# Eight exponentials instead of four made ahead of ScalarE's silu in a selective-scan kernel

## The chip, the cores and the metric

The kernel runs on one core of a Trainium2 chip. The metric is the device time in microseconds of one execution, the median of several. The core has five engines that work through their own instruction streams and meet at semaphores: TensorE (PE), VectorE (DVE), ScalarE (ACT), GpSimd (POOL) and SyncE (SP, which here only issues transfers).

## What is computed

A block with a selective scan (Mamba), followed by a small feed-forward part with one of eight experts per batch. The part that the change touches is this recurrence, for 4 batches of 1024 tokens, 512 channels and 16 states:

```
xs    = silu(conv(xs));   xp = xs @ x_proj_w;   dr, Bm, Cm = split(xp)
delta = softplus(dr @ dt_proj_w + dt_proj_b)
deltaA  = exp(delta * A)            # per token, channel, state
deltaBu = delta * Bm * u            # u = xs
h = deltaA * h + deltaBu;   y = sum_n h * C;   y = (y + u * D) * silu(res)
```

Everything is float32. The output of the whole block has the shape of its input, 4 x 1024 x 256.

## The kernel before

**Tiling.** The tokens are cut into NSEC = 8 sections of TL = 512 tokens, numbered S = 0 to 7 here. Channels lie on the 128 partitions in KI = 4 groups (`dt`), and each section runs over the NS = 16 states (`n`). A slot `i = 16 S + n` is one state of one section, and a position `pos = 4 n + dt`, 0 to 63, one channel group of it. Each engine's program is written out by hand, position by position.

**Work of one position.** ACT makes deltaA as one exponential of 128x512 (L669). DVE runs the recurrence as one scan of 128x512 over deltaA and the product in `h` (L927), and then mostly one multiply-add of a turned piece of `h` into `y` (L937, `add_tile`). POOL makes the products `delta*u*B` for the next slot in two halves (L553, `product`, at pos%4 = 0 and 2) and scales one piece by C (L562, `scale_tile`, z). PE turns `h` by the identity (L1127, `turn`) into two PSUM banks pH, and z into pY (L1135). A product for slot i+1 overwrites the `h` of slot i-2 and so waits until PE has turned all of that one (`s_hT`).

**Where deltaA goes.** Normally into one of two PSUM banks pA, position by position, so that the exponential of a position waits for the scan two positions earlier. An exception are the four positions 42 to 45 (AHEAD = 42): their exponentials are issued together at position 41, into SBUF tiles `hn` and `hnT` that are idle there. Behind them, at position 41, ACT runs `silu_x` (L761) and `silu_g` (L764), one activation of 128x2048 each, with table loads, and from section 2 on a gelu (L822). The last section, S = 7, has no such exception.

**The next section's preparation.** PRE_POS places it among the positions of the current one. At 41 and 42 DVE does a layer norm for the section after next (L973, L979, L911, L916), after which POOL takes the statistics (`ln2_rs`, L577 to L582, position 45). At 43 to 46 PE multiplies xs by w_x (L1231, `dr` and `bc`), which needs `silu_x`. `dr_out` (ACT L770) copies into `hn` at position 45 and waits for the scans out of `hn`. PE's `dt0` to `dt3` (L1250) follow at 47 to 51, and ACT's `dt0_out` to `dt3_out` (L787, L791) write `du` and `delta` of the next section, group by group, at 48, 50, 51 and 52. `softplus0` and `softplus1` (L798, L800) are at 51 and 53; POOL's `delta0`, `du0`, `delta1`, `du1` (L595, L599) at 53 to 56. `du` and `delta` hold two sections each, picked by the section's parity. POOL's `w_out` and `w_o` (L606, L611) stand at 48 and 51 of even sections.

## Time and profile before

| | |
|---|---|
| median of 3 runs | 1223.36 us (1222.09 to 1223.95) |
| the profiled execution's own time | 1221.81 us |
| its span in the trace | 1220.0 us |
| busy: DVE / POOL / PE / ACT | 1033.3 / 939.6 / 928.8 / 704.1 us |
| granted TensorE clock, mean | 0.894 |

A section takes some 135 us (silu_x starts at 154.3, 278.6, 412.4, 545.2, 688.4, 821.4 and 964.7 us in sections 0 to 6). All engines but ACT are busy three quarters of the time or more, so the time is set by a chain that changes from one engine to another, and a delay or a gain has to be read at its own place.

### The profile page before, as it was taken

The numbers are of one execution on the slowest core, as the hardware profiler recorded it, in microseconds if no ns is written. First come the engines' busy times: TensorE is split into PE (matmuls) and PEld (weight loads), VectorE is DVE, ScalarE is ACT, GpSimd is POOL, SyncE is SP. The second block draws the span as 40 slices with busy tenths as digits, with TensorE's granted clock in tenths as the row PEclk, the third lists the DMA queues.
The fourth block names the chain that finished last, engine by engine and source line by source line (L and its number), as shares of the span: only waits on it lengthen the run. The fifth ranks groups of instructions, "written<-read, shape, count | busy, mean of one in ns | idle before, by whom it ended". The sixth has DMA issues, their size and how long they took to land.

```text
span 1220.0 us, 13985 instructions
## 1 busy us (share of the span) xinstructions
PE 928.8 (76%) x4280; PEld 625.9 (51%) x4280; DVE 1033.3 (85%) x1306; ACT 704.1 (58%) x1148; POOL 939.6 (77%) x578
## 2 busy tenths in 40 slices
PE   4857875787577777989697777979687877567788
PEld 1334434543454465655563456645564456456666
DVE  2689988999999989998999889998989879969710
ACT  1525674457555676667645676567755666436352
POOL 5079979997998698897978698896978789758300
PEclk9978986998799899999899898999899898768899
DMA  5112210221033313131133303131132302321010
GB/s 146 33 52 91 78 45 32 89 78 45 25 122 106 103 32 116 51 115 32 44 113 97 111 33 102 55 119 39 44 112 57 121 32 104 120 70 35 1 44 35
DMA packets 64828, 87.79 MB, mean 72 GB/s; under 512 B 15723, under 2 KB 52591, under 8 KB 63727
## 3 DMA queue, kind: packets, MB, share of 16 engines
q1 hardware_dynamic: 61570, 86.89, 22.2%
q8 instruction: 35, 0.57, 0.2%
q10 hardware_dynamic: 3184, 0.02, 0.2%
q14 instruction: 39, 0.31, 0.1%
HBM read 70.80 MB, written 16.09 MB: 71 GB/s over the span
## 4 chain that ended last, share of the span: by engine, by line
PE 34%; DVE 21%; POOL 20%; issue 17%; ACT 7%; DMA 1%; ACTq 1%; DVEq 0%; POOLq 0%; SPq 0%
POOL h L553 9%; DVE h L927 7%; DVE y L937 6%; PE pH L1127 6%; PE pq L1295 4%; PE pp L1213 4%; POOL z L562 4%; PE pp L1231 3%; POOL delta L595 3%; PE pq L1282 2%; DVE hm L973 2%; PE pp L1200 2%; PE pY L1135 2%; PE pA L1282 1%; POOL du L599 1%
## 5 line engine op out<-in xcount | busy, mean ns | idle before, releaser
L553 POOL TENSOR_TENSOR h<-du,b_bc 128x1024 f32<-128x1024 f32 x256 | 604.0, 2372 | 121.9 <-PE pH L1127 79.7
L669 ACT ACTIVATE pA<-delta,A_c 128x512 f32<-128x512 f32 x484 | 332.0, 691 | 275.2 <-DVE h L927 273.4
L1127 PE MATMUL pH<-ident,h 128*128 128x128 f32 x1536 | 257.4, 298 | 115.2 <-DVE y L937 84.0
L927 DVE TENSOR_TENSOR_SCAN h<-pA,carry,h 128x512 f32<-128x512 f32 x244 | 307.1, 1273 | 17.5 <-ACT pA L669 17.3
L927 DVE TENSOR_TENSOR_SCAN h<-pA,h 128x512 f32<-128x512 f32 x240 | 288.3, 1213 | 36.6 <-ACT pA L669 31.8
L937 DVE SCALAR_TENSOR_TENSOR y<-pH,C_t,y 128x512 f32<-128x512 f32 x384 | 280.5, 731 | 32.1 <-PE pH L1127 31.4
L1127 PEld LDWEIGHTS pH<-ident,h 128*128 128x128 f32 x1536 | 197.1, 153 | 195.4 <-DVE y L937 122.4
L562 POOL TENSOR_TENSOR z<-h,c_bc 128x512 f32<-128x512 f32 x128 | 169.0, 1320 | 6.9 <-DVE h L927 6.9
L1200 PE MATMUL pp<-hnT,w_in 128*128 128x512 f32 x248 | 125.0, 602 | 7.2 <-ACT hnT L718 3.7
L1135 PE MATMUL pY<-ident,z 128*128 128x128 f32 x512 | 86.6, 296 | 47.0 <-POOL z L562 46.9
L1213 PE MATMUL pp<-xpre,diag_w 128*128 128x512 f32 x224 | 114.7, 627 | 0.0
L1135 PEld LDWEIGHTS pY<-ident,z 128*128 128x128 f32 x512 | 66.7, 152 | 85.5 <-POOL z L562 62.8
L1231 PE MATMUL pp<-xs,w_x 128*128 128x512 f32 (+1 forms) x120 | 71.0, 736 | 22.3 <-ACT xs L761 22.3
L1295 PE MATMUL pq<-g,w 128*128 128x256 f32 x192 | 58.0, 434 | 2.1 <-ACT g L822 2.1
L1282 PE MATMUL pq<-h2T,w 128*128 128x256 f32 x176 | 48.7, 402 | 10.3 <-issue 6.9
L1333 PE MATMUL pq<-w_out,yg_c 128*128 128x256 f32 x192 | 51.4, 397 | 5.5 <-DVE x L1046 5.5
L1213 PEld LDWEIGHTS pp<-xpre,diag_w 128*128 128x128 f32 x224 | 39.8, 202 | 25.4 <-issue 25.4
L1200 PEld LDWEIGHTS pp<-hnT,w_in 128*128 128x128 f32 x248 | 40.3, 193 | 22.7 <-issue 12.8
L1231 PEld LDWEIGHTS pp<-xs,w_x 128*128 128x128 f32 (+1 forms) x120 | 22.2, 202 | 56.7 <-issue 55.2
L1295 PEld LDWEIGHTS pq<-g,w 128*128 128x128 f32 x192 | 37.9, 215 | 18.2 <-issue 10.8
L1282 PEld LDWEIGHTS pq<-h2T,w 128*128 128x128 f32 x176 | 33.4, 201 | 26.1 <-issue 10.5
L1333 PEld LDWEIGHTS pq<-w_out,yg_c 128*128 128x128 f32 x192 | 36.2, 200 | 19.3 <-issue 16.0
(210 smaller groups left out, 1236.3 us busy)
## 6 DMA issues: line engine op xcount, KB each, us to landing
b_bc<-brow_d SPq DMA_DIRECT2D x64, 512.0 KB, 3.7
c_bc<-crow_d SPq DMA_DIRECT2D x64, 128.0 KB, 4.1
yg_d<-yg_s SPq DMA_DIRECT2D x7, 1024.0 KB, 4.3
yg_c<-yg_d SPq DMA_DIRECT2D x12, 512.0 KB, 5.9
w<-in_L_ffn_W SPq DMA_DIRECT2D x8, 512.0 KB, 3.7
x_t<-in_L_attn_x SPq DMA_DIRECT2D x7, 512.0 KB, 4.1
hx_d<-x_t SPq DMA_DIRECT2D x7, 512.0 KB, 2.9
hx_c<-hx_d SPq DMA_DIRECT2D x12, 256.0 KB, 6.0
```

The lines of the kernel that those rows point to most:

```text
L553: gp.tensor_tensor(h[:, i % HB, two, :], du[:, S % 2, two, :], b_bc[:, i // 2 % 2, i % 2:i % 2 + 1, :].to_broadcast((P, 2, TL)), ALU.mult) ...
L562: gp.tensor_tensor(z[:, j % ZB, :, :], h[:, j % HB, :, LA * P:], c_bc[:, j // 2 % 2, j % 2:j % 2 + 1, :].to_broadcast((P, KI, P)), ALU.mul ...
L669: nc.scalar.activation(exp_place(i, dt), delta[:, S % 2, dt, :], ACT.Exp, scale=A_c[:, dt, n:n + 1]).then_inc(s_dA, 1)
L927: nc.vector.tensor_tensor_scan(h[:, i % HB, dt, :], exp_place(i, dt), h[:, i % HB, dt, :], first, ALU.mult, ALU.add).then_inc(s_scan, 1)
L937: nc.vector.scalar_tensor_tensor(y[:, S % 2, lt, :], pH[(NV * j + lt) % 2][:, :], C_t[:, S % 2, lt, n:n + 1], y[:, S % 2, lt, :], ALU.mult ...
L1127: last = nc.tensor.transpose(pH[(NV * j + lt) % 2][:, dt * P:(dt + 1) * P], h[:, j % HB, dt, lt * P:(lt + 1) * P], ident[:, :])
L1135: last = nc.tensor.matmul(pY[:, dt * P:(dt + 1) * P], z[:, j % ZB, dt, :], ident[:, :], start=False, stop=(j % NS == NS - 1), is_transpose ...
L1200: last = nc.tensor.matmul(bank_of(k, name)[:, :], w_in[:, kd, part + kk * P:part + (kk + 1) * P], hnT[:, kd, :], start=(kd == 0), stop=(kd ...
L1213: last = nc.tensor.matmul(bank_of(k, name)[:, :], diag_w[:, kk, tap, :], xpre[:, kk, tap:tap + TL], start=(tap == 0), stop=(tap == KC - 1))
L1231: last = nc.tensor.matmul(bank_of(k, name)[0:rows, :], w_x[:, kk, cols], xs[:, kk, :], start=(kk == 0), stop=(kk == KI - 1))
L1282: last = nc.tensor.matmul(bk(step[:3])[:, (kk % 2) * CH:(kk % 2 + 1) * CH], w_1[:, kd, kk * P:(kk + 1) * P], w.h2T[:, kd, :], start=(kd == ...
L1295: last = nc.tensor.matmul(bk("down")[:, kd * CH:(kd + 1) * CH], w_2[:, kk, kd * P:(kd + 1) * P], w.g[:, kk, :], start=(kk == 0), stop=(kk ...
```

## The change

ACT makes eight exponentials ahead of the silu, those of positions 42 to 49. The first four go where they went. Those of positions 46 and 47 go into `du`, and those of 48 and 49 into `delta`: both into the half that belongs to the next section, channel groups 2 and 3. Since `dt2_out` and `dt3_out` later write these places, they get a wait for the scan of position 49. The change is made in every section but the last.

```diff
-        AHEAD = 42
+        AHEAD, NAHEAD = 42, 8
         def exp_place(i, dt):
             S, e = i // NS, KI * (i % NS) + dt - AHEAD
-            if S == NSEC - 1 or not 0 <= e < 4:
+            if S == NSEC - 1 or not 0 <= e < NAHEAD:
                 return pA[dt % 2][:, :]
+            if e >= 4:
+                return (du if e < 6 else delta)[:, (S + 1) % 2, 2 + e % 2, :]
             return (hn if e < 2 else hnT)[:, :, :].rearrange("p a c -> p (a c)")[:, e % 2 * TL:(e % 2 + 1) * TL]
...
-                if S == NSEC - 1 or not 0 <= e < 4:
+                if S == NSEC - 1 or not 0 <= e < NAHEAD:
                     wait(act, s_scan, KI * i + dt - 1)
+                elif e >= 4:
+                    wait(act, s_dbu, 2 * NS * S)
...
-                        for e in range(4):
+                        for e in range(NAHEAD):
                             exp(i // NS * NS + (AHEAD + e) // KI, (AHEAD + e) % KI)
...
                     wait(act, s_dbu, 2 * NS * (k - 1))
+                    if kk >= 2:
+                        wait(act, s_scan, 64 * (k - 1) + AHEAD + NAHEAD if k > 0 else 0)
```

The same in the instruction streams, in section 2. In the changed kernel the line numbers are 5 to 7 higher. First ACT around its silu, before and then changed (`xs` and `sres` are the two silus, `g` the gelu):

```order
L669 ACTIVATE hn<-delta,A_c 128x512 x2
L669 ACTIVATE hnT<-delta,A_c 128x512 x2
L682 COPY carry<-h 128x4
L761 ACT_TABLE_LOAD
L761 ACTIVATE xs<-xs 128x2048
L764 ACTIVATE sres<-sres 128x2048
L822 ACT_TABLE_LOAD
L822 ACTIVATE g<-g 128x1024
L658 ACT_TABLE_LOAD
```

```order
L674 ACTIVATE hn<-delta,A_c 128x512 x2
L674 ACTIVATE hnT<-delta,A_c 128x512 x2
L674 ACTIVATE du<-delta,A_c 128x512 x2
L674 ACTIVATE delta<-delta,A_c 128x512 x2
L687 COPY carry<-h 128x4
L766 ACT_TABLE_LOAD
L766 ACTIVATE xs<-xs 128x2048
L769 ACTIVATE sres<-sres 128x2048
```

Four exponentials have moved ahead of the table load and `silu_x`. Then ACT behind the silu, from `dr_out` on, before and changed:

```order
L770 COPY hn<-pp0 128x512
L669 ACTIVATE pA0<-delta,A_c 128x512
L669 ACTIVATE pA1<-delta,A_c 128x512
L773 COPY hn<-pp1 32x512
L669 ACTIVATE pA0<-delta,A_c 128x512
L787 ACTIVATE du<-pp0,dtb_c 128x512
L791 ACTIVATE delta<-pp0,dtb_c 128x512
L669 ACTIVATE pA1<-delta,A_c 128x512
```

```order
L775 COPY hn<-pp0 128x512
L778 COPY hn<-pp1 32x512
L794 ACTIVATE du<-pp0,dtb_c 128x512
L798 ACTIVATE delta<-pp0,dtb_c 128x512
L687 COPY carry<-h 128x4
L782 COPY C_t<-pp1 128x64
L836 ACTIVATE h2T<-pq,b2_c 128x256 x2
L674 ACTIVATE pA0<-delta,A_c 128x512
```

No exponential stands among these copies until that of position 50. Last DVE, whose order is unchanged, but not what its scans (L927, in the changed kernel L934) read; from position 43's multiply-add, before and changed:

```order
L937 SCALAR_TENSOR_TENSOR y<-pH1,C_t,y 128x512
L927 SCALAR_TENSOR_TENSOR h<-hnT,h 128x512 x2
L937 SCALAR_TENSOR_TENSOR y<-pH0,C_t,y 128x512
L927 SCALAR_TENSOR_TENSOR h<-pA0,h 128x512
L937 SCALAR_TENSOR_TENSOR y<-pH1,C_t,y 128x512
L927 SCALAR_TENSOR_TENSOR h<-pA1,h 128x512
L937 SCALAR_TENSOR_TENSOR y<-pH0,C_t,y 128x512
L927 SCALAR_TENSOR_TENSOR h<-pA0,h 128x512
L927 SCALAR_TENSOR_TENSOR h<-pA1,h 128x512
```

```order
L944 SCALAR_TENSOR_TENSOR y<-pH1,C_t,y 128x512
L934 SCALAR_TENSOR_TENSOR h<-hnT,h 128x512 x2
L944 SCALAR_TENSOR_TENSOR y<-pH0,C_t,y 128x512
L934 SCALAR_TENSOR_TENSOR h<-du,h 128x512
L944 SCALAR_TENSOR_TENSOR y<-pH1,C_t,y 128x512
L934 SCALAR_TENSOR_TENSOR h<-du,h 128x512
L944 SCALAR_TENSOR_TENSOR y<-pH0,C_t,y 128x512
L934 SCALAR_TENSOR_TENSOR h<-delta,h 128x512 x2
```

Four scans per section read deltaA from SBUF (`du`, `delta`) instead of PSUM (pA).

## Rows read from the trace of the kernel before

**Rows 1.** The page: busy time of each engine, then the chain by engine and line.

```profile
PE 928.8 (76%) x4280; PEld 625.9 (51%) x4280; DVE 1033.3 (85%) x1306; ACT 704.1 (58%) x1148; POOL 939.6 (77%) x578
...
PE 34%; DVE 21%; POOL 20%; issue 17%; ACT 7%; DMA 1%; ACTq 1%; DVEq 0%; POOLq 0%; SPq 0%
```

**Rows 2.** Timeline of ACT, section 2: start, us, engine, line, operation, [idle before].

```profile
408.44 1.32 ACT L669 ACTIVATE hn<-delta,A_c 128x512 f32<-128x512 f32 x2
409.66 1.33 ACT L669 ACTIVATE hnT<-delta,A_c 128x512 f32<-128x512 f32 x2
...
412.39 1.91 ACT L761 ACTIVATE xs<-xs 128x2048 f32<-128x2048 f32 x1
```

**Rows 3.** Timeline of DVE, section 2, positions 47 to 62.

```profile
428.68 0.75 DVE L937 SCALAR_TENSOR_TENSOR y<-pH,C_t,y 128x512 f32<-128x512 f32 x1 [0.98 <-PE pH L1127]
...
431.42 1.22 DVE L927 TENSOR_TENSOR_SCAN h<-pA,h 128x512 f32<-128x512 f32 x1 [0.86 <-ACT pA L669]
...
439.24 1.22 DVE L927 TENSOR_TENSOR_SCAN h<-pA,h 128x512 f32<-128x512 f32 x1 [1.94 <-ACT pA L669]
...
459.44 1.22 DVE L927 TENSOR_TENSOR_SCAN h<-pA,h 128x512 f32<-128x512 f32 x1 [0.60 <-POOL h L553]
```

**Rows 4.** One line's instructions: DVE's scans, duration in ns as min/median/max.

```profile
L927 DVE TENSOR_TENSOR_SCAN h<-pA,h x240: 1187/1215/1225, 64.4 to 1012.2; 128x512 f32<-128x512 f32 x120
L927 DVE TENSOR_TENSOR_SCAN h<-hn,h x8: 1192/1220/2670, 158.4 to 965.3; 128x512 f32<-128x512 f32 x8
L927 DVE TENSOR_TENSOR_SCAN h<-hnT,h x8: 1196/1215/3303, 163.7 to 970.3; 128x512 f32<-128x512 f32 x8
```

**Rows 5.** Timeline of DVE, section 6, positions 42 to 45.

```profile
962.65 2.12 DVE L927 TENSOR_TENSOR_SCAN h<-hn,h 128x512 f32<-128x512 f32 x1
...
965.33 2.67 DVE L927 TENSOR_TENSOR_SCAN h<-hn,h 128x512 f32<-128x512 f32 x1
...
968.56 5.09 DVE L927 TENSOR_TENSOR_SCAN h<-hnT,h 128x512 f32<-128x512 f32 x2
```

**Rows 6.** Timeline of POOL, section 6, the same stretch and the next product.

```profile
963.64 3.27 POOL L553 TENSOR_TENSOR h<-du,b_bc 128x1024 f32<-128x1024 f32 x1
...
969.30 3.27 POOL L553 TENSOR_TENSOR h<-du,b_bc 128x1024 f32<-128x1024 f32 x1
972.53 3.27 POOL L606 TENSOR_TENSOR w_out<-w_out,post_row 128x1024 f32<-128x1024 f32 x1
980.22 2.35 POOL L553 TENSOR_TENSOR h<-du,b_bc 128x1024 f32<-128x1024 f32 x1 [4.43 <-issue]
```

**Rows 7.** Timeline of POOL, section 2, before and from the statistics on.

```profile
420.24 1.02 POOL L577 TENSOR_TENSOR rs_p<-mv_p,eps_c 128x4 f32<-128x4 f32 x1 [6.37 <-DVE mv_p L916]
...
427.50 2.36 POOL L606 TENSOR_TENSOR w_out<-w_out,post_row 128x1024 f32<-128x1024 f32 x1
```

**Rows 8.** POOL by windows: stretch, its length, busy (instructions), clock, DMA. Sections 0 to 3, 6.

```profile
167.03:196.30 29.27, 29.19 (x16) 0.88 0.07 25
292.96:318.70 25.74, 25.66 (x13) 0.94 0.09 28
425.19:454.50 29.31, 29.23 (x16) 0.96 0.11 34
558.93:587.70 28.77, 25.79 (x14) 0.96 0.11 34
...
972.53:1005.50 32.97, 27.91 (x15) 0.99 0.09 30
```

**Rows 9.** Timeline of POOL, section 3: its two waits in the stretch.

```profile
562.40 2.37 POOL L553 TENSOR_TENSOR h<-du,b_bc 128x1024 f32<-128x1024 f32 x1 [1.12 <-PE pH L1127]
...
570.10 2.37 POOL L553 TENSOR_TENSOR h<-du,b_bc 128x1024 f32<-128x1024 f32 x1 [1.78 <-PE pH L1127]
```

**Rows 10.** Timeline of PE, section 2: the product by w_x, the turn behind it.

```profile
414.45 5.47 PE L1231 MATMUL pp<-xs,w_x 128*128 128x512 f32 x8 [3.32 <-ACT xs L761]
...
421.33 0.66 PE L1127 MATMUL pH<-ident,h 128*128 128x128 f32 x4 [0.97 <-DVE h L927]
```

**Rows 11.** Timeline of PE, section 6: the same product, and the turn directly behind it.

```profile
966.76 5.79 PE L1231 MATMUL pp<-xs,w_x 128*128 128x512 f32 x8 [3.32 <-ACT xs L761]
```

More of the change, by code:

```diff
@@ L686, in scan_part @@
                     at = KI * (i % NS) + p - AHEAD
-                    if i // NS == NSEC - 1 or not 0 <= at < 4:
+                    if i // NS == NSEC - 1 or not 0 <= at < NAHEAD:
                         exp(i, p)
                     if i // NS < NSEC - 1 and at == -1:
-                        for e in range(4):
+                        for e in range(NAHEAD):
                             exp(i // NS * NS + (AHEAD + e) // KI, (AHEAD + e) % KI)
```

## The prediction

> **What bounds the kernel now.** I first read the page. DVE is busy 85% of the span, POOL 77%, PE 76%, ACT only 58%, and the chain that ended last is spread over PE, DVE and POOL, with ACT at 7% [rows 1]. So ACT's own time is not what the kernel is short of; what counts is when it delivers and what it holds back. I then read the timelines of all engines around the silu in each of the seven sections that change.
>
> Section 2 shows the pattern. ACT makes four exponentials, loads a table and starts silu_x at 412.39 [rows 2]. DVE does not wait for ACT meanwhile: it has its layer norm and the four scans made ahead. Its waits come behind: 0.98 us for PE's turn at position 47, 0.86 us for the exponential of position 49 (stuck behind dt0_out), and 1.94 us for that of position 52, behind softplus0 [rows 3]. POOL waits 6.37 us for the layer norm's statistics and takes them up at 420.24 [rows 7]; from there it has no gap until the products of slot 15: 29.23 us busy of 29.31 [rows 8]. That is the end that binds, since DVE waits for POOL's product at 459.44 [rows 3], and the chain of waits runs through POOL's delta, du and products there. Sections 0, 1 and 4 have the same gapless stretch (0 and 1 in [rows 8]; 4 repeats 2). Sections 3 and 5 have two waits of POOL in it, 1.12 and 1.78 us, both for PE's turn [rows 9]. Section 6 has no layer norm: there the end runs from silu_x through PE, which has no slack behind its product by w_x [rows 11], to POOL, idle 4.43 us before a product [rows 6].
>
> **The change part by part.**
>
> *Four exponentials move ahead of the silu.* Their number and size stay. Two take 1.22 us from start to start (408.44 to 409.66 [rows 2]), so four make silu_x, silu_g and the gelu 2.45 us late. Queued behind on PE is the product by w_x, which already waits 3.32 us for silu_x. In section 2 PE has 0.97 us of slack behind it [rows 10], so its turns come some 1.5 us later; in sections 3 and 5 I read 1.65 and 1.52 us of slack in the same place, so some 0.9 us, and in section 6 nothing softens it: 2.4 us. The wait of DVE for the turn of position 47 (0.98 us) grows by as much. It is hidden wherever POOL is later still, which is the next item. An idle PE also works slower for a while: the product takes 5.47 to 5.79 us for 8 matmuls here [rows 10, 11]. A longer idle may add a few tenths of a microsecond; I count it at nothing and keep 1 us per section for the range.
>
> *The waits that go.* The exponentials of 46 to 49 leave the place behind the silu, so the 0.86 us at position 49 goes, and the scans 46 to 49 depend on ACT no more. That is the gain: 0.86 us in each of five sections (2 to 6; sections 0 and 1 have no such wait), and with the 0.22 us that I read behind it at 51 at most 5.2 us in all. The next thing late there is PE, or POOL.
>
> *Four scans read both inputs from SBUF.* This is the term that decides. A scan out of SBUF takes 1.22 us at the median, as out of PSUM (1.215), but its worst cases are 2.67 and 3.30 us [rows 4]. These are the ones of section 6, the only section in which POOL is at work while such scans run: 2.12, 2.67 and 5.09 us for two [rows 5]. In the other six POOL sits in its wait for the statistics just then (6.37 us [rows 7]). The timelines fit a strict turn-taking: the scan issued at 962.65 ends only after the POOL product that ran until 963.6, and POOL's next product, issued at 963.64, takes 3.27 us instead of 2.36 [rows 6]. The same at 969.30 and 972.53. So each meeting costs POOL 3.27 - 2.36 = 0.91 us, and DVE the rest of the POOL instruction that is under way, up to 2.36 us.
>
> The Trainium skill says the same on its page "SBUF — State Buffer", section "Who interferes with whom": a VectorE instruction with two SBUF inputs contends with a GpSimd instruction that reads SBUF, and the later one is blocked until the first is done. It speaks against this change, and by it a scan out of PSUM, which has one SBUF input, would never wait for POOL; the pA rows agree, with a maximum of 1.225 us [rows 4]. By that rule each late scan that finds POOL reading pays, which is the sum below; by the plain median of the `hn` scans the sum would be that of the first rival.
>
> Positions 46 to 49 come at 424.7 to 432.6 in section 2, after POOL has restarted. So each of the four scans now meets POOL. Replayed in section 2: z runs until 425.2, scan 46 behind it; product, scan 47, w_out (at 427.50 before [rows 7]), scan 48, product, scan 49, each waiting for the other. DVE loses about 0.5 + 1.7 + 1.2 + 2.3 = 5.7 us in waits for POOL and gets back the 0.98 and 0.86 us, so scan 50 starts about 4 us late. ACT's exponential 51 waits for scan 49, with dt2_out and softplus0 queued behind it, but this is partly taken up: the 1.94 us wait at position 52 shrinks, and DVE is about 2.7 us late there. POOL is late by 4 x 0.91 = 3.65 us, and has no gap to take that up. So POOL carries the delay: 3.65 us at position 62.
>
> The added waits cost nothing: dt2_out follows the exponential of 51 in ACT's queue, which already waits for the same scan, and the wait on the products of the section before is long met. SP's queue and the transfers are not moved.
>
> **The sum.**
> - Sections 0, 1, 2 and 4, POOL without a gap: 4 x 3.65 = 14.6 us.
> - Sections 3 and 5: POOL has 1.12 + 1.78 = 2.90 us of waits [rows 9] to take up 3.65 us: 0.75, and the turns are a little later: 0.8 each, 1.6 us.
> - Section 6: 2.4 us by PE up to the product of 980.22; scans 46 and 47 then fall into POOL's idle time, 48 and 49 meet it: 2 x 0.91 = 1.8; a gap of 0.55 us that I read before 987.92 is taken up: 3.7 us.
>
> Together 19.9 us on the profiled execution's own 1221.8 us: 1241.7. The median of the runs is 1.5 us above that, so I predict 1243 us, slower by 1.6%.
>
> Bounds of the unknown price: a meeting costs POOL 0.91 us where one was seen; the least is nothing (a scan in a gap, and then the gain of 5.2 us counts), the most a whole scan, 1.22 us: 4 x 4.88 + 2 x 2.0 + 4.3 = 27.8 us, 1251. With 1 us of slower PE in each section 1258. I take 0.91 because three rows show it and nothing about the tiles differs.
>
> **Rivals.**
> - *Nothing collides* (faster). If POOL is done with its instruction whenever a scan comes, or reading `du` and `delta` doesn't block it, only the removed waits are left: -5.2 us, 1218. It decides if POOL is idle in at least most of the 28 scans; against it stand 29.23 of 29.31 us busy [rows 8] and the 3.30 us scan [rows 4]. Chance 5%.
> - *Only the late silu costs.* The collisions vanish in waits that are there anyway, and the 2.45 us come through where PE binds: 2.4 in section 6, 1.5 in 2 and 4, 0.9 in 3 and 5, and 0.4 in 0 and 1, where I read 2.1 us of slack: 8.0, less the gain of 5.2: +3, 1226. Chance 8%, half of it within 0.2%.
> - *DVE is the one that carries it*, not POOL: ACT's exponential 51 is held by scan 49, its queue is not caught up, and DVE stays late by 4 to 6 us in every section: 7 x 5 = 35 us, 1258. For it speaks that DVE is the busiest engine; against it, the idle 1.94 and 1.36 us at 52 and 54, which take it up. Chance 15%.
> - *The change does nothing measurable*, the waits lost and won cancelling within 0.2%, 1223: 4%.
>
> **How the numbers follow.** The forecast has 68%, with its own range of 1234 to 1252. The range that should hold 8 times in 10 reaches down to 1232 and up over the rival in which DVE carries it: 1232 to 1260. About 0.2%, 2.4 us, is what a measurement of this kernel can tell from no change. Faster by more: 5%; within it: 8%; slower by more: 87%.
>
> **What would show it.** In the profile of the changed kernel the scans out of `du` and `delta` should take 1.7 to 3.5 us each in most sections, while those out of `hn` and `hnT` stay as they are; POOL's products next to them 3.2 us instead of 2.36. silu_x should start 2.45 us later after the exponentials of position 41, and PE wait some 5.8 us for it. The stretch of POOL from its statistics to the product of slot 15 should be about 3.7 us longer in sections 0, 1, 2 and 4, and less in 3 and 5. The prediction is wrong if the scans out of `du` stay at 1.2 us, or if they are long but DVE's later waits take the delay up and POOL's stretch keeps its length.

## The result: 15 us slower, and the profile after

| | before | after |
|---|---|---|
| median (4 runs each, side by side) | 1222.72 us | 1238.07 us (1237.1 to 1238.34) |
| profiled execution, its span | 1221.81, 1220.0 us | 1238.14, 1236.3 us |
| granted TensorE clock, mean | 0.894 | 0.885 |

The ratio is 1.0124, 95% interval 1.0108 to 1.014. The prediction was 1243 us (1232 to 1260): the sign and the range hold, and the rise is 15.4 us where some 20 were forecast (19.9 on the profiled execution, where 16.3 came).

The page after, the same two lines as in [rows 1]:

```profile
PE 930.4 (75%) x4280; PEld 629.4 (51%) x4280; DVE 1058.8 (86%) x1306; ACT 703.3 (57%) x1148; POOL 960.7 (78%) x578
...
PE 34%; POOL 22%; DVE 17%; issue 16%; ACT 8%; DMA 2%; ACTq 1%; DVEq 0%; POOLq 0%; SPq 0%
```

The counts of instructions are the same, but POOL is busy 21.1 us longer and DVE 25.5 us longer: instructions have become longer. 21.1 us are 23 times 0.91 us. A count in the traces agrees: of POOL's instructions for `h`, z and w_out, 9 take 0.9 to 1.0 us more than is usual for them before, and 32 after. Share of the chain went from DVE to POOL.

DVE's scans by where deltaA lies (ns, min/median/max), as in [rows 4]. Those with a carry are the odd sections:

```profile
L934 DVE TENSOR_TENSOR_SCAN h<-pA,h x224: 1187/1212/1225, 64.1 to 1027.6; 128x512 f32<-128x512 f32 x112
L934 DVE TENSOR_TENSOR_SCAN h<-hn,h x8: 1190/1209/2123, 158.7 to 977.3; 128x512 f32<-128x512 f32 x8
...
L934 DVE TENSOR_TENSOR_SCAN h<-du,h x8: 1214/1584/2669, 166.8 to 991.6; 128x512 f32<-128x512 f32 x8
L934 DVE TENSOR_TENSOR_SCAN h<-delta,h x8: 1619/2771/3317, 172.2 to 997.7; 128x512 f32<-128x512 f32 x8
...
L934 DVE TENSOR_TENSOR_SCAN h<-du,carry,h x6: 1581/1922/2669, 296.4 to 851.0; 128x512 f32<-128x512 f32 x6
L934 DVE TENSOR_TENSOR_SCAN h<-delta,carry,h x6: 2216/2448/2864, 301.8 to 857.2; 128x512 f32<-128x512 f32 x6
```

A scan out of PSUM never takes longer than 1.225 us without a carry. The same scan out of `du` or `delta` takes up to 3.3 us, and out of `delta` never less than 1.6.

Section 2, the timeline of POOL, as in [rows 7] (start, us, line, operation, [idle before]):

```profile
421.59 2.67 POOL L556 TENSOR_TENSOR h<-du,b_bc 128x1024 f32<-128x1024 f32 x1 [2.32 <-ACT carry L687]
428.12 1.02 POOL L580 TENSOR_TENSOR rs_p<-mv_p,eps_c 128x4 f32<-128x4 f32 x1 [3.87 <-DVE mv_p L923]
...
433.06 3.27 POOL L556 TENSOR_TENSOR h<-du,b_bc 128x1024 f32<-128x1024 f32 x1
436.29 3.27 POOL L609 TENSOR_TENSOR w_out<-w_out,post_row 128x1024 f32<-128x1024 f32 x1
439.51 3.29 POOL L556 TENSOR_TENSOR h<-du,b_bc 128x1024 f32<-128x1024 f32 x1
442.76 2.19 POOL L565 TENSOR_TENSOR z<-h,c_bc 128x512 f32<-128x512 f32 x1
```

And DVE beside it:

```profile
432.60 1.58 DVE L934 TENSOR_TENSOR_SCAN h<-du,h 128x512 f32<-128x512 f32 x1
434.54 0.75 DVE L944 SCALAR_TENSOR_TENSOR y<-pH,C_t,y 128x512 f32<-128x512 f32 x1 [0.36 <-PE pH L1134]
435.21 2.20 DVE L934 TENSOR_TENSOR_SCAN h<-du,h 128x512 f32<-128x512 f32 x1
...
438.54 5.34 DVE L934 TENSOR_TENSOR_SCAN h<-delta,h 128x512 f32<-128x512 f32 x2
...
466.18 2.34 DVE L934 TENSOR_TENSOR_SCAN h<-pA,h 128x512 f32<-128x512 f32 x2 [1.03 <-POOL h L556]
...
470.95 1.22 DVE L934 TENSOR_TENSOR_SCAN h<-pA,h 128x512 f32<-128x512 f32 x1 [0.84 <-POOL h L556]
```

Four POOL instructions in a row are 0.91 to 0.93 us longer each, z among them (2.19 us beside 1.27 at 432.13 in the trace before). The two engines alternate: scan, POOL, scan, POOL. This is what the Trainium skill says on its page "SBUF — State Buffer", section "Who interferes with whom", of a VectorE instruction with two SBUF inputs and a GpSimd instruction that reads SBUF, and the traces bear it out in each direction: the PSUM scans keep their 1.225 us, the others don't. The profile counts the blocked time as busy. DVE waits for POOL's products at positions 60 and 62: 1.03 us at 466.18, where there was no wait before, and 0.84 at 470.95, where it was 0.60 [rows 3]. The stretch of POOL, from its first product to the end of its last, for sections 2, 0 and 3:

```profile
433.06:466.03 32.97, 24.79 (x140) 18.49 (x140) 29.46 (x31) 21.86 (x39) 32.89 (x16) 0.95 0.10 30
167.26:200.17 32.91, 18.74 (x96) 11.93 (x95) 28.16 (x25) 21.14 (x37) 32.83 (x15) 0.84 0.06 22
568.73:598.88 30.15, 24.75 (x140) 18.45 (x140) 27.58 (x29) 19.39 (x32) 28.48 (x13) 1.00 0.09 32
```

(Window, length, busy time of PE, PE's loads, DVE, ACT and POOL with counts, clock, DMA.) The lengths were 29.31, 29.27 and 28.77 us [rows 8]: longer by 3.66 and 3.64 us, which is just the four, and by 1.38 in section 3, where POOL has waits.

ACT's silu and PE's product behind it, in section 2 and then in section 6, as in [rows 2, 10, 11]:

```profile
422.73 1.91 ACT L766 ACTIVATE xs<-xs 128x2048 f32<-128x2048 f32 x1
```

```profile
424.79 5.51 PE L1238 MATMUL pp<-xs,w_x 128*128 128x512 f32 x8 [5.31 <-ACT xs L766]
...
981.17 5.50 PE L1238 MATMUL pp<-xs,w_x 128*128 128x512 f32 x8 [5.77 <-ACT xs L766]
```

Section 2 is 7.89 us late at position 41, so silu_x (before: 412.39) is a further 2.45 us late, as forecast. The product is not slower in these two sections (5.47 and 5.79 us before), and in section 0 it is faster (6.50, now 5.09). In sections 1, 3, 4 and 5 it is slower by 0.34, 0.78, 0.37 and 0.37 us. Section 3, before and after:

```profile
547.22 5.64 PE L1231 MATMUL pp<-xs,w_x 128*128 128x512 f32 x8 [3.17 <-ACT xs L761]
```

```profile
559.50 6.42 PE L1238 MATMUL pp<-xs,w_x 128*128 128x512 f32 x8 [5.62 <-ACT xs L766]
```

The product's time goes with the clock granted while it runs: 5.09 us at 0.72, 5.79 at 0.63, 6.42 at 0.57.

**By section.** The most useful table compares when DVE starts the same scan in both traces. How much later is the scan of position 0 of the next section, less how much later the scan of position 41 already was? That is the section's growth; the last columns are the seven together, what the rest of the program adds, and the net, which is how much more time passes from the first scan of the program to its last.

| us | 0 | 1 | 2 | 3 | 4 | 5 | 6 | sum | rest | net |
|---|---|---|---|---|---|---|---|---|---|---|
| predicted | 3.65 | 3.65 | 3.65 | 0.8 | 3.65 | 0.8 | 3.7 | 19.9 | 0 | 19.9 |
| after | 3.3 | 3.7 | 3.6 | 1.4 | 3.8 | 1.1 | 3.4 | 20.2 | -4.1 | 16.1 |

The sum was forecast within 0.3 us, and a part of that is luck: sections 3 and 5 came out 0.9 us above their forecasts together, 0 and 6 0.65 us below. The 4 us by which the prediction is high arise in the rest, where it had put nothing.

### The profile page after: what moved, and what is told of

It reads as the page before. It is cut to its first block, busy times and chain, and to the rows that moved or that the text cites. A ratio compares the mean times of both kernels' runs of the same rounds, so it can differ in the third digit from the quotient of the medians.

```text
span 1236.3 us, 13987 instructions
## 1 busy us (share of the span) xinstructions
PE 930.4 (75%) x4280; PEld 629.4 (51%) x4280; DVE 1058.8 (86%) x1306; ACT 703.3 (57%) x1148; POOL 960.7 (78%) x578
## 4 chain that ended last, share of the span: by engine, by line
PE 34%; POOL 22%; DVE 17%; issue 16%; ACT 8%; DMA 2%; ACTq 1%; DVEq 0%; POOLq 0%; SPq 0%
POOL h L556 11%; DVE h L934 6%; DVE y L944 6%; PE pH L1134 5%; PE pq L1302 4%; POOL z L565 4%; PE pp L1220 4%; PE pp L1238 4%; POOL delta L598 3%; PE pq L1289 2%; PE pp L1207 2%; PE pY L1142 2%; PE pA L1289 1%; POOL du L602 1%; DVE hm L980 1%
## 5 line engine op out<-in xcount | busy, mean ns | idle before, releaser
L556 POOL TENSOR_TENSOR h<-du,b_bc 128x1024 f32<-128x1024 f32 x256 | 616.3, 2422 | 120.6 <-PE pH L1134 76.7
L674 ACT ACTIVATE pA<-delta,A_c 128x512 f32<-128x512 f32 x456 | 312.7, 691 | 269.0 <-DVE h L934 267.4
L934 DVE TENSOR_TENSOR_SCAN h<-pA,carry,h 128x512 f32<-128x512 f32 x232 | 291.7, 1271 | 11.2 <-ACT pA L674 11.0
L934 DVE TENSOR_TENSOR_SCAN h<-pA,h 128x512 f32<-128x512 f32 x224 | 268.6, 1211 | 28.6 <-ACT pA L674 22.6
L565 POOL TENSOR_TENSOR z<-h,c_bc 128x512 f32<-128x512 f32 x128 | 176.8, 1381 | 5.6 <-DVE h L934 5.6
L1220 PE MATMUL pp<-xpre,diag_w 128*128 128x512 f32 x224 | 112.2, 614 | 0.0
L1238 PE MATMUL pp<-xs,w_x 128*128 128x512 f32 (+1 forms) x120 | 71.3, 738 | 38.5 <-ACT xs L766 38.5
L1302 PE MATMUL pq<-g,w 128*128 128x256 f32 x192 | 55.5, 419 | 2.0 <-ACT g L829 2.0
L1340 PEld LDWEIGHTS pq<-w_out,yg_c 128*128 128x128 f32 x192 | 34.9, 193 | 20.2 <-issue 17.3
```

Source lines behind the costliest of these rows:

```text
L556: gp.tensor_tensor(h[:, i % HB, two, :], du[:, S % 2, two, :], b_bc[:, i // 2 % 2, i % 2:i % 2 + 1, :].to_broadcast((P, 2, TL)), ALU.mult) ...
L565: gp.tensor_tensor(z[:, j % ZB, :, :], h[:, j % HB, :, LA * P:], c_bc[:, j // 2 % 2, j % 2:j % 2 + 1, :].to_broadcast((P, KI, P)), ALU.mul ...
L674: nc.scalar.activation(exp_place(i, dt), delta[:, S % 2, dt, :], ACT.Exp, scale=A_c[:, dt, n:n + 1]).then_inc(s_dA, 1)
L934: nc.vector.tensor_tensor_scan(h[:, i % HB, dt, :], exp_place(i, dt), h[:, i % HB, dt, :], first, ALU.mult, ALU.add).then_inc(s_scan, 1)
L1220: last = nc.tensor.matmul(bank_of(k, name)[:, :], diag_w[:, kk, tap, :], xpre[:, kk, tap:tap + TL], start=(tap == 0), stop=(tap == KC - 1))
L1238: last = nc.tensor.matmul(bank_of(k, name)[0:rows, :], w_x[:, kk, cols], xs[:, kk, :], start=(kk == 0), stop=(kk == KI - 1))
```

## Where the rest gives back: the TensorE clock

Ahead of position 41 of the same sections, where no instruction has changed, the delay shrinks: by 1.7 us between positions 11 and 13 of section 3, by 1.7 at the same place of section 6, and by 1.5 between 37 and 38 of section 6. It grows by 0.9 in section 0. At positions 12 and 13 of section 6 the scans start 2.50 us apart before (895.92, 898.42) and 1.36 us apart after (910.53, 911.89). PE's work there, first before and then after:

```profile
892.02 0.63 PE L1190 MATMUL pp<-ident,hn 128*128 128x128 f32 x4 [2.81 <-issue]
892.49 1.87 PE L1295 MATMUL pq<-g,w 128*128 128x256 f32 x4
894.15 1.06 PE L1127 MATMUL pH<-ident,h 128*128 128x128 f32 x4
895.00 1.06 PE L1190 MATMUL pp<-ident,hn 128*128 128x128 f32 x4
```

```profile
907.17 0.63 PE L1197 MATMUL pp<-ident,hn 128*128 128x128 f32 x4 [1.74 <-issue]
907.63 1.03 PE L1302 MATMUL pq<-g,w 128*128 128x256 f32 x4
908.50 0.60 PE L1134 MATMUL pH<-ident,h 128*128 128x128 f32 x4
908.94 0.60 PE L1197 MATMUL pp<-ident,hn 128*128 128x128 f32 x4
```

The same matmuls take 1.87, 1.06, 1.06 and then 1.03, 0.60, 0.60 us. The windows give the granted clock, before, then after:

```profile
872.00:892.00 20.00, 13.79 (x90) 10.84 (x89) 19.08 (x24) 13.40 (x22) 20.00 (x11) 1.00 0.10 35
892.00:896.00 4.00, 3.98 (x17) 3.53 (x18) 3.58 (x5) 1.36 (x2) 0.81 (x2) 0.57 0.64 262
```

```profile
887.00:907.00 20.00, 16.23 (x92) 13.64 (x90) 19.17 (x24) 13.37 (x22) 20.00 (x11) 0.86 0.11 35
907.00:911.00 4.00, 3.74 (x21) 2.96 (x22) 4.00 (x6) 2.70 (x5) 2.11 (x2) 1.00 0.64 262
```

This is the reading. Before, PE is at its full level (2.4 GHz) for 20 us in which POOL is busy every microsecond, and near its lower level (1.2 GHz) in the 4 us that follow, in which PE is busy 3.98 of 4.00. After, a low stretch falls into the 20 us under POOL, where it costs nothing (the delay of DVE's scans stays at 15.1 us there), and PE is at full level when it binds. The three other places agree. The clock between the scans of 11 and 13 was 0.81 before and 1.00 after in section 3, and between those of 37 and 38 it was 0.82 and 1.00 in section 6; in section 0, where 1.7 us were lost between positions 13 and 14, it was 1.00 before and 0.62 after. The mean clock fell from 0.894 to 0.885 and yet the time came back: it matters where the slow stretches lie. The drop at 892 us follows 20 us in which PE had work for 13.79; after, the stretch of low clock lay within the corresponding 20 us and was over in time. The Trainium skill, page "TensorE: Matmul & The Clock Gate", section "Part 1: The HAM clock gate", has the clock set by how busy PE has recently been. The trace agrees in so far as the level falls just where PE is busiest (3.98 of 4.00 us), so that it doesn't follow the work under way. No run here changed the clock alone, so this part rests on reading the traces.

## The experiments

All are beside the kernel before (medians between 1221.75 and 1222.04 us on the chips used). The table has the profiled execution by section, as above, of eight of the runs; the four others have their numbers in the text.

| us | 0 | 1 | 2 | 3 | 4 | 5 | 6 | sum | rest | net |
|---|---|---|---|---|---|---|---|---|---|---|
| sbuf_in_place | 3.7 | 3.7 | 3.6 | 0.5 | 3.7 | 0.6 | 1.1 | 17.0 | +1.8 | 18.8 |
| late_silu | 0.0 | 0.1 | 1.2 | 1.2 | 0.9 | 1.1 | 2.2 | 6.8 | -10.4 | -3.6 |
| pool_pad | 2.6 | 3.0 | 2.9 | 0.0 | 3.0 | 0.0 | 0.0 | 11.5 | -0.4 | 11.1 |
| dve_pad | 0.0 | 3.1 | 0.0 | 0.2 | 0.1 | 0.3 | -0.1 | 3.6 | -0.4 | 3.2 |
| pad_and_late | 3.0 | 3.1 | 3.0 | 1.1 | 2.9 | 1.0 | 2.3 | 16.3 | -6.5 | 9.8 |
| six_ahead | 1.8 | 1.8 | 1.7 | 0.0 | 1.7 | 0.0 | 1.6 | 8.6 | -2.1 | 6.5 |
| eight_not6 | 3.3 | 3.7 | 3.6 | 0.9 | 3.7 | 1.0 | 0.9 | 17.2 | -3.1 | 14.1 |
| carry_first | 3.3 | 3.7 | 3.7 | 0.9 | 3.7 | 1.4 | 4.0 | 20.6 | -4.9 | 15.7 |

**sbuf_in_place: the place in SBUF, without the order.** From the changed kernel; the exponentials 46 to 49 are again issued at their own positions.

```diff
-                if S == NSEC - 1 or not 0 <= e < NAHEAD:
+                if S == NSEC - 1 or not 0 <= e < 4:
                     wait(act, s_scan, KI * i + dt - 1)
-                elif e >= 4:
-                    wait(act, s_dbu, 2 * NS * S)
+                    if S < NSEC - 1 and 4 <= e < NAHEAD:
+                        wait(act, s_dbu, 2 * NS * S)
...
-                    if i // NS == NSEC - 1 or not 0 <= at < NAHEAD:
+                    if i // NS == NSEC - 1 or not 0 <= at < 4:
                         exp(i, p)
...
-                        for e in range(NAHEAD):
+                        for e in range(4):
```

> Only what the scans read is changed: the exponentials of positions 46 to 49 stay in their places behind the silu, but are written to du and delta in SBUF instead of pA. silu_x is not later than before. If the meetings of SBUF scans with POOL are the cost (3.65 us a section in sections 0, 1, 2, 4, less in 3, 5 and 6), the time is 1233 to 1240 us and the scans out of du and delta take 1.6 to 3.3 us. If the late silu is the cost, the time stays within 1221 to 1226 us.

Measured: 1239.57 us, with executions from 1234.3 to 1240.7; ratio 1.0129 (1.0106 to 1.0153). With silu_x where it was, sections 0, 1, 2 and 4 grow as in the changed kernel (0 by 0.4 us more). So these four sections owe nothing to ACT's order; the SBUF place alone does it. Sections 3, 5 and 6 lose 0.9, 0.5 and 2.3 us of their growth: that part is the late silu's. The kernel as a whole is no faster than the changed one for it: in the profiled execution, one of the slower ones, the rest adds 1.8 us where it gave back 4.1 there.

**late_silu: the order, without the place.** From before; four exponentials more ahead of the silu, whose results nobody reads.

```diff
                     if i // NS < NSEC - 1 and at == -1:
...
                             exp(i // NS * NS + (AHEAD + e) // KI, (AHEAD + e) % KI)
+                        S, n = i // NS, i % NS
+                        wait(act, s_dbu, 2 * NS * S)
+                        for e in range(4):
+                            nc.scalar.activation((du if e < 2 else delta)[:, (S + 1) % 2, 2 + e % 2, :],
+                                                 delta[:, S % 2, e, :], ACT.Exp, scale=A_c[:, e, n:n + 1])
```

> Only the silu is made late: the kernel before, with four additional exponentials ahead of the silu into du and delta whose results nobody reads; all scans read what they read before. silu_x should be 2.45 us late in each of seven sections. If the port is the cost: +3 to +6 us (section 6 gives 2.4, the others little), 1226 to 1229 us. If the late silu is the cost: 1235 us or more.

Measured: 1218.65 us, ratio 0.9993 (0.9974 to 1.0013), which is no difference from before, where 3 to 6 us more were expected. Its twelve executions fall into two groups, eight between 1217.5 and 1218.8 us and four between 1224.2 and 1227.3, with mean clocks of 0.886 to 0.892 and 0.877 to 0.883. The profiled one, of the first group, shows both halves. The late silu costs 6.8 us in all, 2.2 of them in section 6, and 10.4 us come back in the rest. Of these, 1.7 us each come between positions 11 and 13 of sections 3, 4, 5 and 6, and 1.5 at position 37 of section 6, which are the places of the changed kernel and the like places of two more sections. Its window on the work of 892 to 896 us reads

```profile
890.00:894.00 4.00, 3.90 (x22) 2.85 (x21) 4.00 (x5) 3.08 (x6) 2.14 (x1) 1.00 0.64 262
```

So a delay of PE's product, useless in itself, seems to pay for itself by where it moves the slow stretches, in some executions more than in others.

**pool_pad: POOL's delay alone.** From before; one more POOL operation per position 46 to 49, which nobody reads, 0.81 us each (28 of them, 22.6 us busy).

```diff
+                    at = KI * (i % NS) + p
+                    if i // NS < NSEC - 1 and 46 <= at < 50:
+                        wait(gp, s_pad, 4 * (i // NS) + at - 46)
+                        gp.tensor_tensor(pad[:, :], w_in[:, 0, 0:280], w_in[:, 1, 0:280], ALU.mult).then_inc(s_pad, 1)
                     if i + 1 < SLOTS and p in (0, 2):
                         product(i + 1, p // 2)
```

> The kernel before, with one more POOL operation of about 0.9 us (280 elements per partition, nobody reads it) at each of the positions 46 to 49 in sections 0 to 6: POOL is late by as much as in the changed kernel, but no scan reads du or delta, ACT's order is that of before, and DVE meets nobody. My theory (POOL carries the delay): the growth from position 41 of a section to position 0 of the next is about 3.6 us in sections 0, 1, 2 and 4, 0.8 or less in 3 and 5, 1 to 3 in 6; together 15 to 18, of which the clock gives 3 to 5 back: 1233 to 1238 us. Rival (DVE carries it, since its own waits for POOL come to 5.7 us per section there): a delay of POOL alone is mostly taken up; under 1 us per section, 1222 to 1228.

Measured: 1233.69 us, ratio 1.0093 (1.0075 to 1.0111). Each operation puts POOL's next instruction off by 0.74 us, 2.96 us for the four, and sections 1, 2 and 4 grow by 2.9 to 3.0. In section 2 the scans at 46 to 59 are not late at all against position 41; 1.7 us appear at position 60 and the other 1.2 at 62, and at both DVE waits for POOL. That is the chain that the prediction named. Sections 3 and 5 take the delay up entirely, as 2.96 us against 2.90 us of waits [rows 9] should. In section 6 it is taken up too, where the sum of the prediction would leave 0.9 us; this is not explained. The median lies at the lower edge of the expected range, and partly by luck: the sections add up to 11.5 us and not to 15 or more, but next to nothing came back in the rest.

**dve_pad: VectorE's delay alone.** From before; some 1 us of extra statistics ahead of each scan of 46 to 49.

```diff
+                    if i < SLOTS and i // NS < NSEC - 1 and 46 <= at < 50:
+                        wait(dve, s_pad, 4 * (i // NS) + at - 46)
+                        for j in range(3):
+                            last = nc.vector.bn_stats(pad[:, j, :], w_in[:, j % 2, 256 * j:256 * j + 256])
+                        last.then_inc(s_pad, 1)
                     scan(i, p)
```

> The kernel before, with about 1.1 us of extra VectorE work (three batch-norm statistics of 256 elements that nobody reads, with one input each) ahead of the scans at each of the positions 46 to 49 in sections 0 to 6. VectorE is late at position 50 by 3 to 4.5 us, as in the changed kernel, but POOL's instructions are not lengthened. My theory: in sections 0, 1, 2 and 4 the waits further on take VectorE's delay up, and less than 1.2 us of it is left at position 62; in sections 3, 5 and 6, where POOL has gaps, 0.5 to 2 us are left. Together 4 to 9 us, less what the clock gives back: 1223 to 1230 us. Rival (DVE carries it): 3 to 4.5 us are left in each section, 1243 us and more.

Measured: 1225.55 us, ratio 1.0031 (1.002 to 1.0042). DVE is 1.7 to 3.9 us later at position 50 than at 41 in sections 0 to 5 (0.7 in section 6), and at 62 nothing is left of it, or 0.3 us. Only section 1 kept 3.1 us. The traces show why: DVE's waits for ACT at positions 52 to 54 take up 0.6 us of the delay, and behind them DVE has only one wait up to the next section, for PE's turn, 0.57 us in the kernel before and 0.33 in this one. In section 0 DVE waits 3.39 us for POOL at position 60, which takes the delay up; section 1 has no such wait, and POOL has no w_out and w_o (some 3.6 us) to make there, as in all odd sections. From section 2 on the waits of DVE for ACT at 49 to 52 are longer and take it up. The seven sections add 3.6 us, where 4 to 9 were expected. So elsewhere the most loaded engine takes some 4 us of extra work per section nearly for nothing, while POOL passes 3 us on in full. POOL's own busy time stays (940.8 us). This is against the rival in which DVE carries the delay, but for section 1.

**pad_and_late: both side effects, no scan from du or delta.** pool_pad and late_silu together, with one difference: the four extra exponentials stand ahead of those of 42 to 45 and not behind them.

> The kernel before with both side effects of the change and none of its scans from du and delta: the extra POOL operation of about 0.8 us at each of the positions 46 to 49, and the four extra exponentials ahead of the silu that nobody reads. If the rise is made of a POOL delay and a late silu and needs no more than these two, the growth by section is that of the POOL operations alone in 0, 1, 2 and 4 (2.6 to 3.0 us, the late silu hidden under it), that of the late silu alone in 3 and 5 (1.1 to 1.2), and 2.2 to 3 us in 6: 16 to 17 us, less a clock give-back of 2 to 5: 1234 to 1238 us, like the changed kernel less 0.15 us per lengthened POOL instruction. Rival (the delays add up, POOL's and TensorE's one behind the other): 2.9 + 1.2 us in sections 2 and 4, and 18 us and more in all, 1238 to 1241 us.

Measured: 1237.4 us, with executions from 1231.0 to 1242.7; ratio 1.0145 (1.0101 to 1.0189). The growth by section is the larger of the two parts where POOL binds (3.0, with the silu's 1.2 hidden under it) and the silu's where POOL has gaps (1.1 and 1.0), 16.3 in all as the first theory has it. With 0.91 for 0.74 us per POOL instruction it comes near the changed kernel: 4 x 4 x 0.17 = 2.7 us more, 19.0 of 20.2, and most of what is missing is section 6's. The median alone would not tell the two theories apart (1238 us is the border between them, and the profiled execution is the fastest); the growth by section does. The scatter of its executions goes with the mean clock again (0.89 in the fastest, 0.873 in the slowest).

**six_ahead: half the dose.** The changed kernel with NAHEAD = 6, so that only positions 46 and 47 read SBUF.

> Six exponentials ahead instead of eight: only the scans of positions 46 and 47 read SBUF (du). If each meeting costs POOL 0.91 us, sections 0, 1, 2 and 4 lose 1.8 us each, 3 and 5 nothing since POOL has 2.9 us of waits there, section 6 about 1.2 us by a silu 1.22 us late: +8 us, 1229 to 1233 us. If the price depends on the count of meetings only weakly, it is as the changed kernel, 1238.

Measured: 1229.19 us, ratio 1.0058 (1.004 to 1.0077). Two meetings, 1.7 to 1.8 us in sections 0, 1, 2 and 4: 0.9 each, half of eight's 3.65. Sections 3 and 5 grow by nothing, as expected.

**eight_not6: section 6 as before.** The changed kernel with four exponentials ahead in section 6.

> The changed kernel, but with four exponentials ahead of the silu in section 6, as before, and eight in sections 0 to 5. It prices section 6, which grows by 3.4 us in the changed kernel. Theory (a late silu_x through TensorE, and two meetings with POOL): the growth in section 6 falls from 3.4 to about 0, 1234 to 1236 us. Rival: the 3.4 us there are a give-back of what the clock gained ahead of it (3.2 us in the same section), and only the sum of the two counts: 1236.5 to 1238.5 us.

Measured: 1234.91 us, ratio 1.0104 (1.0081 to 1.0126). Section 6 grows by 0.9 instead of 3.4, and the median is 3.2 us lower. It is real and not a mere echo of the clock. The 0.9 us that stay are those of PE's product, which takes 6.72 us here, at a clock of 0.54, beside 5.79 before [rows 11], after the same wait:

```profile
978.87 6.72 PE L1241 MATMUL pp<-xs,w_x 128*128 128x512 f32 x8 [3.32 <-ACT xs L769]
```

**carry_first: the wait that I had not seen.** In the changed kernel POOL waits 2.32 us for ACT's copy of the carry, which stands behind the eight exponentials (the row at 421.59). Here the copy goes first.

```diff
                     if i // NS < NSEC - 1 and at == -1:
+                        keep_last(i - 1)
                         for e in range(NAHEAD):
...
-                if p == 1 and 0 <= i - 1 < SLOTS:
+                if p == 1 and 0 <= i - 1 < SLOTS and not (i // NS < NSEC - 1 and KI * (i % NS) + p == AHEAD - 1):
                     keep_last(i - 1)
```

> The changed kernel, but ACT copies the carry of slot 9 ahead of the eight exponentials instead of behind them. That takes away the 2.3 us wait of POOL for this copy (which the prediction did not have). Theory: the wait only takes the place of a part of the wait for the layer norm's statistics; POOL's stretch behind it keeps its length, 1236.5 to 1238.5 us. Rival: POOL's late product delays the scan's partner work and the statistics with it, and its removal brings 1 to 2.3 us in each of the sections 0, 1, 2 and 4: 1229 to 1234 us. The silu comes 0.2 us later in both.

Measured: 1239.34 us, ratio 1.0144 (1.0124 to 1.0163), no better than the changed kernel and 0.8 us above the expected range. POOL, in section 2:

```profile
428.06 1.02 POOL L580 TENSOR_TENSOR rs_p<-mv_p,eps_c 128x4 f32<-128x4 f32 x1 [6.36 <-DVE mv_p L924]
```

The statistics come at 428.06 instead of 428.12. The 2.32 us had only been taken from the wait for them.

**eight_early and four_early: the block ahead of the exponential of position 41.** The first is the changed kernel, the second the kernel before, with the block issued at position 40, so that silu_x comes nearer. The scans of 41 and behind wait for the count that this order gives; those lines are left out here.

```diff
-                    if i // NS < NSEC - 1 and at == -1:
+                    if i // NS < NSEC - 1 and at == -2:
```

> The changed kernel with the eight exponentials ahead of the exponential of position 41 and of conv3's copy, where ACT idles 2.29 us for PE, instead of directly ahead of the silu; scans 41 to 49 wait for the count that this order gives. silu_x comes some 2.3 us earlier than in the changed kernel, the scans meet POOL as there. If the port is the cost: 1233 to 1238 us. If the late silu is: about 1223.

> The kernel before, with its four exponentials issued at position 40, ahead of the exponential of position 41 and of ACT's copy of conv3, instead of right behind them. The opposite direction for silu_x (about 2.3 us nearer to the start of the four), at the price of the exponential of position 41 and the conv3 copy coming 2 to 4.9 us later. Theory from the earlier look with eight of them: what is moved behind the block costs more than the silu gains, 1223 to 1230 us, the cost being in DVE's wait for the exponential of position 41. Rival (the silu's place decides, as the prediction has it for section 6): 1219 to 1221 us.

Measured: 1249.69 us, ratio 1.0225 (1.0207 to 1.0242), for eight, and 1219.03 us, ratio 0.9969 (0.9957 to 0.998), for four. I missed both, in opposite directions. Eight exponentials hold up the one of position 41 by 4.9 us, and DVE stands for it, ahead of the layer norm (section 1 of eight_early):

```profile
286.26 1.28 DVE L938 TENSOR_TENSOR_SCAN h<-pA,carry,h 128x512 f32<-128x512 f32 x1 [3.18 <-ACT pA L674]
```

Four hold it up by 2.45 us only, most of which DVE makes good by position 42 (in sections 0, 1, 3 and 5 it is 0.8 to 1.3 us late at 41 and not late at all at 42, against position 39). Section 6 gains 3.0 us; sections 2, 3 and 4 lose 1.1, 1.5 and 2.3. Counted from position 39 the seven sections of four_early lose 1.3 us together, and the kernel is 2.6 us faster from the first scan to the last only because 3.9 come back in the rest. So its gain is not that of the earlier silu alone. In section 2 PE starts the product 1.2 us earlier, at 413.24, but works through it at a clock of 0.56 (0.67 before), and through the next group of turns and the second part of the product at 0.59 (1.00 before):

```profile
413.24 6.54 PE L1235 MATMUL pp<-xs,w_x 128*128 128x512 f32 x8 [0.84 <-ACT xs L761]
...
422.57 1.12 PE L1131 MATMUL pH<-ident,h 128*128 128x128 f32 x4 [2.35 <-DVE h L931]
423.62 2.99 PE L1235 MATMUL pp<-xs,w_x 128*32 128x512 f32 x4
```

Before, the same three took 5.47, 0.66 [rows 10] and 1.90 us.

**early_6: the early block in section 6 alone.** From before, with the condition on `at` as above for section 6 only.

> The kernel before, with the four exponentials issued at position 40 in section 6 alone; the other sections as before. In the run with that order in every section the growth was -3.0 us in section 6, near 0 in 0, 1, 3 and 5, and +1.1 and +2.5 us in 2 and 4. Theory: only section 6 has nothing but silu_x in its way, so it keeps the -3.0 us and is rid of the rest: 1217 to 1219.5 us, at or a little below the run with the order in all sections. Rival (the clock gives a gain back as it gave losses back): 1220 to 1222 us.

Measured: 1218.32 us (twelve executions, 1215.67 to 1222.3), ratio 0.997 (0.9958 to 0.9982). It is 0.3% faster than before and equal to four_early; the 3.4 us of the median are near the 3.0 of the theory. Its profiled execution is the slowest of the twelve and gained only 1.6 us in section 6: the product took 6.63 us there and 5.23 in the trace of four_early, though both start it after the same idle of 0.87 us. The clock was 0.55 and 0.70 meanwhile.

**early_product: filling POOL's wait.** From before; both halves of the product of slot 12 ahead of the statistics, in the 6.4 us that POOL idles.

```diff
-                        product(i + 1, p // 2)
+                        pair = i // NS < NSEC - 1 and i % NS == 11
+                        if not (pair and p == 2):
+                            product(i + 1, p // 2)
+                        if pair and p == 0:
+                            product(i + 1, 1)
```

> The kernel before, but POOL makes both halves of the product of slot 12 before it takes up the layer norm's statistics, in the 6.4 us that it idles there, instead of one before and one after. If POOL's gapless stretch from the statistics to slot 15 is what binds (my theory), one instruction of 2.36 us leaves it in sections 0, 1, 2 and 4: 9.4 us less, some of it given back by the clock and by scans from hn and hnT that now meet POOL: 1212 to 1219 us. Rival (DVE or PE is as late as POOL, or the early product meets the scans of positions 43 to 45 and holds back the statistics): 1221 to 1227 us.

Measured: 1234.96 us, ratio 1.0099 (1.0082 to 1.0115): 13 us slower where I had hoped for a gain. POOL's wait was not free time on its data path. DVE does its layer norm there, on two inputs from SBUF. The four instructions of L973 at 277.70 in section 1 took 4.79 us, and take, in early_product:

```profile
277.82 6.89 DVE L977 SCALAR_TENSOR_TENSOR hm<-x_t,mv_p,pre_row 128x256 f32<-128x256 f32 x4
```

The statistics come 2.2 us later, which eats what the move saves, and POOL then waits 3.25 us for PE's turn ahead of its next product. The seven sections grow by 15.0 us in all.

## Why the prediction was right, and what it missed

- **POOL's 0.91 us per meeting, four in a row: right.** Four instructions of 3.27, 3.27, 3.29 and 2.19 us, a stretch longer by 3.66, growth of 3.3 to 3.8 against 3.65. sbuf_in_place ties it to the SBUF place, six_ahead to the number of scans.
- **"POOL carries the delay": right in sections 0, 2 and 4, not in 1.** pool_pad passes its delay on, dve_pad hardly. DVE's own delay by position 50 (3.2 us in section 2 over position 41, forecast 4) fell to 1.3 at 52 (forecast 2.7) through the wait that was named, and the rest at 60 and 62 is POOL's. The prediction read DVE's wait for POOL's product in section 2 and took sections 0, 1 and 4 to be like it. Section 1 has no such wait before the change: there DVE is 3.5 us late from position 52 on, and up to the next section it then has only one short wait, for PE's turn (0.57 us before, 0.73 after), so it keeps the delay. POOL is as late (its product lands 0.1 us ahead of the scan of 60), and either delay alone gives 3 us there (pool_pad 3.0, dve_pad 3.1). That section's 3.7 for 3.65 us is right with half of its cause.
- **silu_x late by 2.45 us: right**, and PE's wait of 5.31 to 5.77 us from section 2 on (6.21 and 4.20 in sections 0 and 1). The trace sums it to 38.5 us in the seven sections, before 22.3. Slower matmuls behind the longer idle were counted at nothing in the sum: in four of the seven sections the product took 0.34 to 0.78 us longer, in section 2 it stayed, and in sections 0 and 6 it was faster.
- **Sections 3 and 5: 1.4 and 1.1 us for 0.8 each, and another owner.** The 0.8 us were forecast as what POOL's waits don't take up. That holds where the scans alone are changed: sbuf_in_place has 0.5 and 0.6. In the changed kernel POOL has only three meetings there, 2.7 us, which its waits of 2.90 us could take up, and the growth is whole at position 52 already. late_silu has 1.2 and 1.1: it is the late product, which the prediction put at 0.9 us and which was itself 0.78 and 0.37 us longer. POOL's stretch grew because PE came later, not the reverse.
- **Section 6: 3.4 of 3.7 us.** late_silu has 2.2 of the 2.4 us forecast for PE, and 2.2 us are there at position 52 of the changed kernel; the other 1.2 us appear at 62, where DVE waits 0.83 us for an exponential and ACT, ahead of it, 1.69 us for POOL. The scans of 46 and 47 found POOL idle (1.22 and 1.21 us) and those of 48 and 49 met it (5.02 us for two), as forecast. sbuf_in_place has this part by itself: 1.1 us, where the prediction's terms give 1.8 - 0.55.
- **"The added waits cost nothing": right in price, incomplete in kind.** The waits for `s_scan` cost nothing, but the carry's copy got a new place behind the exponentials and made POOL wait 2.32 us. carry_first shows that this is hidden.
- **The step that failed** is the one that let a delay of a section pass to the end undiminished. The sum of seven growths was added to 1221.8 us as it stood. In the rest of the program 4.1 us came back. By the traces this is because the shift moved low stretches of PE's clock out of places where PE binds; no run changed the clock alone. The prediction had thought of the clock only as a cost, next to the product by w_x.

Of the rivals, *nothing collides* is refuted by the scans; *only the late silu costs* is a true part of the effect (6.8 us before the clock, forecast 8.0), but hidden where POOL binds; *DVE carries it* is refuted by dve_pad, except in section 1, where it is true of the changed kernel too.

The gain counted in the first rival, up to 5.2 us of waits of DVE for ACT, was there and worthless: such waits fell from 49.1 to 33.6 us over the program, while DVE's scans grew by more.

## What to carry to other kernels

Before data is moved from PSUM to an idle SBUF tile, look at which engine reads it with what second operand, and what POOL does at that moment: a VectorE instruction with two SBUF inputs and a POOL instruction that reads SBUF lengthen each other, and the bill is paid by whichever of the two has no gap. To find that one, add a little useless work to each engine separately and see which of the delays reaches the end; it can be another engine in another section, or both. And a sum of local delays is good to some microseconds only, where PE's clock changes level along the way.

## What the hardware did that I had not expected

- The price of a meeting for POOL doesn't depend on the length of its instruction: 2.36 to 3.27 us for 1024 elements per partition, 1.28 to 2.19 for 512. For DVE it is what is left of POOL's instruction, so up to 3.3 us for a scan of 1.2.
- Layer-norm instructions with two SBUF inputs do the same: L973 has a median of 490 ns before and 1846 ns in early_product, over all 28.
- A kernel can have executions several microseconds apart with the same instructions: 1217.5 to 1227.3 us in late_silu, 1231.0 to 1242.7 in pad_and_late, where the changed kernel stays within 1.3. The mean granted clock goes with it within one kernel. Between kernels it says less: the changed one has the lower mean (0.885 beside 0.894), and yet lost less time than its sections grew by.
- The same eight matmuls of PE's product took from 3.67 us (section 4 of four_early, at a granted clock of 1.00) to 6.72 us (eight_not6, at 0.54).
